# First pass of a four-layer graph network: one-hot TensorE columns in place of the duplicate search, which moves to the edge-filter stage

**Profiler page.** The page is one execution under the profiler, slowest core; times in us unless marked ns, Lnnn a source line. Parts: engine busy times, 40 slices in busy tenths (PEclk is TensorE's granted clock), DMA queues, the critical chain, the costliest instruction groups (busy, mean ns, idle before and its releaser), DMA issues. The chain is left out here.

```text
span 12390.0 us, 145860 instructions
## 1 busy us (share of the span) xinstructions
PE 7645.0 (62%) x31891; PEld 3827.4 (31%) x31891; DVE 5358.2 (43%) x12220; ACT 757.7 (6%) x1951; POOL 6718.0 (54%) x6467
## 2 busy tenths in 40 slices
PE   2000168878577775777747777577765777667774
PEld 1000057777422222222222222222222222222221
DVE  3333434444444443444434444344444444444444
ACT  1000011111300001000010000100001000000000
POOL 4666668888444445444454444545445444555445
PEclk7555567777788887888878888788877888778886
DMA  4333345555422222222222222222222222222223
GB/s 152 129 124 124 121 78 77 77 76 77 93 72 73 77 74 74 74 77 73 77 74 74 76 74 75 73 76 75 76 86 82 74 73 77 88 70 78 73 77 96
DMA packets 577190, 1037.11 MB, mean 84 GB/s; under 512 B 158085, under 2 KB 415697, under 8 KB 522771
## 3 DMA queue, kind: packets, MB, share of 16 engines
q0 software_dynamic: 299264, 420.06, 16.1%
q1 hardware_dynamic: 265409, 610.43, 13.9%
q10 hardware_dynamic: 12156, 3.38, 0.1%
HBM read 489.43 MB, written 552.42 MB: 84 GB/s over the span
## 5 line engine op out<-in xcount | busy, mean ns | idle before, releaser
L1015 POOL DMA_INDIRECT WORK<-table,stage x5152 | 4944.7, 960 | 4999.2 <-DVE WORK L1133 3224.5
L1207 PE MATMUL bank<-TF,XF 128*128 128x512 bf16 x14700 | 5043.5, 425 | 2143.0 <-DVE TF L1106 1442.4
L1106 DVE TENSOR_TENSOR TF<-AF,bank 128x3584 bf16<-128x3584 bf16 x1050 | 2117.8, 2017 | 3384.2 <-remote 2913.6
L1207 PE MATMUL bank<-TF,Z 128*128 128x512 bf16 x7350 | 3106.1, 423 | 358.3 <-issue 353.8
L1207 PEld LDWEIGHTS bank<-TF,XF 128*128 128x128 bf16 x14700 | 1521.7, 106 | 4486.4 <-issue 1698.6
L1399 POOL DMA_INDIRECT acc<-TOT,stage x832 | 1302.6, 1566 | 275.6 <-issue 201.9
L1133 DVE SCALAR_TENSOR_TENSOR WORK<-WORK,RESET 128x128 f32<-128x128 f32 x2928 | 1026.3, 351 | 752.9 <-DMA WORK<-table 403.3
L1207 PEld LDWEIGHTS bank<-TF,Z 128*128 128x128 bf16 x7350 | 786.4, 107 | 1493.9 <-issue 829.6
L1133 DVE SCALAR_TENSOR_TENSOR WORK<-WORK,KEEP 128x128 f32<-128x128 f32 x2296 | 803.9, 350 | 927.1 <-issue 465.8
L1184 PE MATMUL bank<-S,ones_bf 2*128 2x512 bf16 x208 | 125.1, 602 | 1165.6 <-DVE NR L1142 463.3
L1039 ACT COPY TOT<-bank 128x512 f32<-128x512 f32 x150 | 87.8, 585 | 8150.6 <-issue 4082.1
(11 more groups left out here) (254 smaller groups left out, 3667.9 us busy)
## 6 DMA issues: line engine op xcount, KB each, us to landing
run_rows<-WORK SPq DMA_DIRECT2D x357, 1024.0 KB
WORK<-table,stage POOLq DMA_INDIRECT x5152
WORK<-table ACTq DMA_DIRECT2D x4608, 0.5 KB
WORK<-table SPq DMA_DIRECT2D x4608, 0.5 KB
fill_rows<-Z SPq DMA_DIRECT2D x52, 1024.0 KB
WORK<-fill_rows SPq DMA_DIRECT2D x104, 512.0 KB
table<-TF SPq DMA_DIRECT2D x56, 384.0 KB
AF<-src_keys SPq DMA_DIRECT2D x150, 128.0 KB, 3.1
```

The source lines that it names most:

```text
L1015: pool.indirect_dma_start(RUN[:, b, k, :], None, table, table_row(table, stage[:, b, k:k + 1]))\
L1106: dve.tensor_tensor(OHOT[:, (h * CHUNKS + c) % 2, :, :].rearrange("p k (a e) -> p k a e", e=SPREAD), EKEYS[:, 1 - h, :].rearrange("p (a e) ...
L1207: i = nc.tensor.matmul(bank(2 + h)[:, 0:BATCH], PIECES[n][:, c * PART + k, :], OHOT[:, ((h + 1) * CHUNKS + c) % 2, k, :], start=c + k + n ...
```

**Timings so far.**

| what | before |
|---|---|
| time, median of 3 runs (lowest, highest) | 12375.73 us (12375.58, 12377.24) |
| time of the profiled execution | 12391.77 us |
| span of the profile | 12390.0 us |
| busy share PE, DVE, ACT, POOL | 62%, 43%, 6%, 54% |
| granted TensorE clock over the span | 0.762 |
| first pass | from about 180 to 1475 us |
| filter stage | from about 1.6 to 3.2 ms |
| six later passes | from about 3.35 to 12.3 ms, a new one starts about every 1.5 ms |
| splitting of the table ahead of the third pass (`L1078`, `L1095`) | ScalarE from 4857.41 to 4875.70 us, first scan of VectorE at 4875.82 us |

**Computes.**

```python
# layer 0: graph convolution after batch norm; layer 3: two of them
msg = H[src] * norm[:, None]
out = jax.ops.segment_sum(msg, dst, num_segments=n)
...
# layer 1: continuous filter, one 128x128 filter product for each edge
h = x @ W_in2f.T
Wij = smu(f_ij @ W_f1.T + b_f1) @ W_f2.T + b_f2
Wij = Wij * rcut_ij[:, None]
x_ij = h[idx_j] * Wij
agg = jax.ops.segment_sum(x_ij, idx_i, num_segments=h.shape[0])
...
# layer 2: four edge convolutions with a segment maximum
msg = diff @ tw.T + tb + phi[dst]
agg = jax.ops.segment_max(msg, dst, num_segments=x.shape[0])
```

**Patch.**

- The first pass takes the form of the six others: 4 of 32 columns from TensorE, one of 64 row by row, with the table split ahead of it. It clears `fill_rows` as before, from another tile of zeros. It now brings `X` and the table back at its end, as their tiles hold the pieces and the one-hot matrices; `X` is stored for that in the first block.
- The duplicate search leaves the first pass. In the filter stage the comparison that was made there anyway (`L1581`) also accumulates its row sums, one small operation per 4 columns picks the first of each set, and ScalarE writes the indices of 4 columns at a time in place of 16.
- In all passes the splitting goes group by group through PSUM, by other operations; the semaphores between stages are cleared by one instruction of SyncE in place of one for each on three engines.

```diff
-        split, reduced_once = sem("split"), sem("reduced_once")
+        split, rest, split_mid, split_low = sem("split"), sem("rest"), sem("split_mid"), sem("split_low")
...
-                    for s in cleared[0::3]:
-                        sp.sem_clear(s)
-
-                @block.scalar
-                def _(act):
-                    for s in cleared[1::3]:
-                        act.sem_clear(s)
-
-                @block.tensor
-                def _(pe):
-                    for s in cleared[2::3]:
-                        pe.sem_clear(s)
+                    sp.sem_clear(range(cleared[0].num, cleared[-1].num + 1))
...
+                dve.wait_ge(src_turned, 3 * TB)
+                st.then(dve.tensor_single_scalar(seg[:, 3:4], iota_p[:], float(N_PAD), ALU.add))
+                st.did(dve.tensor_scalar(SCAT[:], SRCF[:], seg[:, 3:4], None, ALU.subtract))
...
+                pool.iota(KEYS_I, [[P, NT], [0, SPREAD]], base=ONE, channel_multiplier=1)
...
+                sp.wait_ge(x_in, 32)
+                for g in range(NG):
+                    sp.dma_start(group_rows(x_rows, g), X[:, gsl(g), :]).then_inc(x_saved, 16)
...
+                sp.wait_ge(x_saved, 16 * NG)
...
-
-            if k == SOLO and not leaders:
+        def turns(k):
+
+            if k == SOLO:
                 return T // COLS - (ROUNDS - 1)
...
+
+            def rest_banks(g):
+
+                return products(g, 2 * (g % 3))
...
-                        if hybrid and (j % COLS >= OWN or j == SOLO) and not (first and j < COLS):
+                        if (j % COLS >= OWN or j == SOLO) and not (first and j < COLS):
...
-                body(0)
-                if not hybrid:
-                    act.addr_align(256, max_nops=8)
-                    with act.Fori(1, ROUNDS) as it:
-                        body(it)
-                    return
-                for n in range(3):
-                    for g in range(NG):
-                        wait(act, reduced_once, (n - 1) * NG + g + 1 if n else 0)
-                        act.copy(PIECES[n][:, gsl(g), :], TBL[:, gsl(g), :]).then_inc(split, 1)
+                for b in range(BUFS):
+                    indices(b, b)
+                for g in range(NG + 1):
+                    if g < NG:
+                        wait(act, split_low, g - 2)
+                        for t, n, ps in rest_banks(g):
+                            act.copy(ps, TBL[:, gsl(g, t, n), :])
+                        act.copy(PIECES[0][:, gsl(g), :], TBL[:, gsl(g), :]).then_inc(split, 1)
+                    if g > 0:
+                        act.wait_ge(rest, g)
+                        for t, n, ps in rest_banks(g - 1):
+                            i = act.copy(PIECES[1][:, gsl(g - 1, t, n), :], ps)
+                        i.then_inc(split_mid, 1)
...
-                if hybrid:
-                    st.did(dve.tensor_copy(bank(6)[:, 0:LOW * KW], KEYS[:, 0:LOW * KW]))
-                    st.did(dve.tensor_copy(bank(7)[:, 0:(CHUNKS - LOW) * KW], KEYS[:, LOW * KW:CHUNKS * KW]))
-                    st.join()
-                    for n in range(2):
-                        for g in range(NG):
-                            dve.wait_ge(split, n * NG + g + 1)
-                            dve.tensor_tensor(TBL[:, gsl(g), :], TBL[:, gsl(g), :], PIECES[n][:, gsl(g), :],
-                                              ALU.subtract).then_inc(reduced_once, 1)
-                    dve.wait_ge(split, 3 * NG)
+                if fill:
+                    dve.memset(blank, 0.0).then_inc(blanked, 1)
+                st.did(dve.tensor_copy(bank(6)[:, 0:LOW * KW], KEYS[:, 0:LOW * KW]))
+                st.did(dve.tensor_copy(bank(7)[:, 0:(CHUNKS - LOW) * KW], KEYS[:, LOW * KW:CHUNKS * KW]))
+                st.join()
+                for g in range(NG + 1):
+                    if g < NG:
+                        dve.wait_ge(split, g + 1)
+                        for t, n, ps in rest_banks(g):
+                            i = dve.tensor_tensor(ps, ps, PIECES[0][:, gsl(g, t, n), :], ALU.subtract)
+                        i.then_inc(rest, 1)
+                    if g > 0:
+                        dve.wait_ge(split_mid, g)
+                        dve.wait_ge(rest, g)
+                        for t, n, ps in rest_banks(g - 1):
+                            i = dve.tensor_tensor(PIECES[2][:, gsl(g - 1, t, n), :], ps,
+                                                  PIECES[1][:, gsl(g - 1, t, n), :], ALU.subtract)
+                        i.then_inc(split_low, 1)
...
-                        if leaders:
-                            q = j // QUAD
-                            if j % QUAD == 0:
-                                dve.wait_ge(spread, it * (SPAN // QUAD) + q + 1)
-                                wait(dve, compared, t - QUAD)
-                            dve.scalar_tensor_tensor(FT[:, 0, j % (2 * QUAD) * P:(j % (2 * QUAD) + 1) * P]
-                                                     if j % (2 * QUAD) < GROUP else NR[:, 0, 0, :],
-                                                     bank(q % 2)[:, j % QUAD * P:(j % QUAD + 1) * P],
-                                                     SRCF[:, ds(t, 1)], lower[:], ALU.is_equal, ALU.mult,
-                                                     accum_out=SCAT[:, ds(t, 1)]).then_inc(compared, 1)
...
-                if leaders:
-
-                    trash = G[:, :, :].rearrange("p a f -> p (a f)")[:, 0:T]
-                    st.then(dve.tensor_single_scalar(seg[:, 3:4], iota_p[:], float(N_PAD), ALU.add))
-                    st.did(dve.tensor_single_scalar(SCAT[:], SCAT[:], 1.0, ALU.is_equal))
-                    st.did(dve.tensor_scalar(trash, SRCF[:], seg[:, 3:4], None, ALU.subtract))
-                    st.join()
-                    st.then(dve.tensor_tensor(SCAT[:], SCAT[:], trash, ALU.mult))
-                    st.then(dve.tensor_scalar(SCAT[:], SCAT[:], seg[:, 3:4], None, ALU.add))
+                if fill:
+                    st.then(dve.memset(AF[:], 1.0))
...
-                        nc.tensor.matmul(bank(q % 2), ones_bf[:], SROW[:, c % 2, k * QUAD * P:(k + 1) * QUAD * P],
-                                         start=True, stop=True).then_inc(spread, 1)
-                if leaders:
-                    body(0)
-                    with pe.Fori(1, ROUNDS) as it:
-                        body(it)
-                    pe.wait_ge(compared, T)
-
...
-                if hybrid:
-                    pe.wait_ge(split, 3 * NG)
-                    gather_rows(1, 1, first=True)
-                    pe.addr_align(256, max_nops=8)
-                    with pe.Fori(1, ROUNDS) as it:
-                        for h in range(2):
-                            gather_rows(it * 2 + h, h)
-                    turn_rows(LAST, LAST % 2)
+                pe.wait_ge(split_mid, NG)
+                pe.wait_ge(split_low, NG)
+                gather_rows(1, 1, first=True)
+                pe.addr_align(256, max_nops=8)
+                with pe.Fori(1, ROUNDS) as it:
...
-                                load_src(c + 1, (b + 1) % 2)
-                            hold(sp, zeroed[b % 2], it * (8 * BUFS) + 16 * (b // 2))
+                        if fill:
                             hold(sp, reduced, c * HALF + HALF // 2)
-                            sp.dma_start(fill_view[:, ds(c * HALF * F, HALF * F)], zeros[:])\
+                            sp.dma_start(fill_view[:, ds(c * HALF * F, HALF * F)], blank)\
                                 .then_inc(zeroed[b % 2], 16)
...
-                        if hybrid and not last:
+                        if not last:
                             solo(it, b)
-                if leaders:
-                    load_src(0, 0)
-                else:
-                    load_keys(1, 1)
+                load_keys(1, 1)
+                if fill:
+                    sp.wait_ge(blanked, 1)
...
-        layer(False, idx_sum, post_gcn(None), True, [WT[:, 1, :]], (None, plain_rows), leaders=True,
-              scatter=True)
+        layer(False, idx_sum, post_gcn(None), True, [WT[:, 1, :]], (None, plain_rows), scatter=True,
+              back=("table", "x"))
...
                 def body(it):
                     for j in range(UNROLL):
                         h, a = j // HALF, j % ACCS
-                        if j % HALF == 0:
-                            hold(pool, staged, it * 2 + h + 1)
                         n = it * (16 * UNROLL // ACCS) + 16 * (j // ACCS)
...
                         wait(act, added[a], (n - 1) * 16)
+                    act.wait_ge(staged, n + 1)
                     act.copy(TOT[:, q % 2, :], bank(1)).then_inc(totalled, 1)
+
+                def indices(it, q):
+
+                    n = it * QI + q
+                    h, k = q // CQ, q % CQ * QUAD
+                    act.wait_ge(picked, n + 1)
+                    act.activation(stage[:, h, k:k + QUAD], pick[:, q % 4, :], ACT.Identity, bias=seg[:, 3:4])\
```

(99 more changed lines are left out.)

6 lines of the change are left out of this document (removed).

**Predicted.** It took the first pass's new form to be paced as the second pass, by scans, one-hot operations and waits. Terms 103, 10, 15, 5, 0 and minus 5 gave plus 128 us, taken as plus 114: 12490 us, range 12430 to 12550.

**After the run.** Run time stayed within half a per cent, up by 0.48%.

| what | before | after |
|---|---|---|
| time, median of 8 runs (lowest, highest) | 12374.41 us (12364.58, 12379.53) | 12433.14 us (12424.16, 12438.97) |
| ratio, 95% interval | | 1.0048 [1.0037, 1.0059] |
| span of the profile | 12390.0 us | 12442.1 us |
| granted TensorE clock over the span | 0.762 | 0.795 |

The kernel became 58.7 us slower; the profiled spans differ by 52.1 us. The slices of the page after, 311 us each, show the first pass (slices 2 to 5) with the look of the later ones: PE at 7, clock at 8.

The account below looks back on a forecast made before the run.

Parts of the forecast that it names:

- The first pass, slower by the pace of the later ones: First pass: 1.698 us a column as in the second pass, against 1.556; 832 columns, less about 15 us at ends, plus 103.
- the split and the clearing of `fill_rows`: First pass: table split ahead of it, partly hidden by early gathers, plus 10 us; clearing meeting the one-hot loads, plus 5.
- That relieving GpSimd and VectorE's search would not help, as they do not set the pace of the new form: First pass: relieving GpSimd and VectorE's search (0.345 us a column) does not touch what sets the new form's pace.
- That the old first pass was paced by gathers and scans: Old first pass: 448 gathers and 450 scans in 700 us set its pace, 1.556 us a column.
- Bringing X and the table back, plus 15 with the store of X: End of first pass and first block: bringing X and the table back, and storing X, together cost plus 15 us.
- The filter stage, minus 5: Filter stage: GpSimd's scatters set the pace, VectorE has room for row sums, and waits that go save 5 us.
- The new splitting of the table and the new clearing of the semaphores in all passes, zero: All passes: PSUM copies some 3 us longer each, 18 us of ScalarE saved, shorter semaphore clearing gives about as much back: zero.
- The strongest way to the other side, a first pass as long as before and a time of 12330 us: Without the search VectorE runs ahead in the first pass; filter stage loses 0.05 us a column; 12330 us; faster 0.10.

**Why the prediction was right in its direction, and about twice too large.**

The prediction was 12490 us, plus 114, from a first pass that grows; the measured change is plus 58.7 us. It said slower, which it is, and the time lies at the lower edge of its range.

**The main cause of the slowdown is the form that the first pass was given**, with 4 of 32 columns from TensorE and one of 64 fetched row by row. From its first gather to its last scan it took 1394.9 us in place of 1284.4, plus 110.5 us, and the way from there to the filter stage 14.9 us more. When the changed kernel had its first pass gather all columns again, it took 12212.71 us and that pass 1179.9 us: the TensorE and row-by-row columns cost 215.0 us, and moving the duplicate search away, with the loads and waits that served it, gave back 104.5 us of them.

**The first pass, slower by the pace of the later ones: right.** The forecast took 0.142 us a column from the two old passes and came, with the split and the clearing of `fill_rows`, to 118 us; measured 110.5. The clearing of `fill_rows` hardly counts: this pass takes 1394.9 us with it and the later ones 1392.8 to 1394.6 us without.

**That relieving GpSimd and VectorE's search would not help, as they do not set the pace of the new form: right, but what sets it was only partly seen.** The forecast named VectorE's waits ahead of its one-hot operations (they make the one-hot matrices that TensorE multiplies with), these operations themselves, and GpSimd's wait for scans. With TensorE's products cut to a third the pass still took 1378.8 us. With the row-by-row column gathered by GpSimd like the others it took 1270.0 us, and with both 1123.2 us. So the first limit is the column that SyncE and ScalarE fetch by 128 transfers of one row each: in one round of 64 columns SyncE's queue was busy with 32 of them for 25.67 us on end, ScalarE's with 48 for 48.55 us, and the key loads stand in the queue behind them; whether the landing of the rows or these queues count most was not parted. TensorE's products are the second limit, close behind: with the column gone two thirds of them are worth 146.8 us. The waits ahead of the one-hot operations are large, 549.7 us over the changed first pass, but 493.0 us of them came after TensorE's products had freed the one-hot buffer, by the semaphore updates in the trace. With the products cut to a third these waits fell to 215.3 us without the pass gaining more than 16.1 us. So they are real and not simply TensorE's time; what holds VectorE in them is open.

**That the old first pass was paced by gathers and scans: incomplete.** The same gathers without the search took 1179.9 us in place of 1284.4. TensorE's granted clock rose in that pass from 0.50 to 0.82 (500 to 1200 us), where TensorE was busy for 67.7 us before and for 505.1 us after.

**Bringing X and the table back, plus 15 with the store of X: the number came out, its parts did not.** The way from the last scan to the first scatter grew by 14.9 us. The transfers back, issued on SyncE's queue ahead of the last stores of the pass, cost more than that: GpSimd's first gather from the stored rows started 27.1 us behind the last scan, and 2.6 us before the change; with gathers alone and nothing to bring back it was 2.8 us. The rest of the way became 9.7 us shorter (175.7 us in place of 185.4), and it was 6.7 us shorter with the new clearing alone and 4.7 us with the new split alone. That the sum is near the forecast is partly luck. The store of X is hidden: the first pass began at 177.7 us, and at 178.1 us with the new clearing alone.

**The filter stage, minus 5: right in number, not for its reason.** GpSimd's scatters set its pace, and from first to last they took 1550.5 in place of 1555.6 us, although VectorE accumulates row sums there now. The forecast put this down to waits that go, but the idle time before a scatter stayed at 0.304 us. A scatter became 6 ns shorter (1559 in place of 1565 ns), which over 832 of them is 5.0 us; why, no run shows.

**The new splitting of the table and the new clearing of the semaphores in all passes, zero: this step failed.** The forecast counted the copies through PSUM as 3 us longer a pass and let the clearing pay for it. Instead the six later passes became 42.4 us shorter and the five gaps between them 10.0 us, and the first pass began 9.9 us earlier; this is for the most part what made the forecast about twice too large. With the new split alone the kernel before fell from 12385.61 to 12341.43 us and its later passes from 8404.1 to 8357.3 us; with the new clearing alone it fell to 12358.94 us. What the forecast took for the cost of the split, operations of ScalarE and VectorE ahead of the first scan, was small (this scan came 1.6 us later). What ran beside it was left out, though it stood in the trace of before: while VectorE subtracted with both operands in SBUF, a gather of GpSimd took 1.43 us for the most part, and elsewhere 0.95 us. With one operand in PSUM it stays at 0.95 us. That the new split brings the gain of some 8 us a pass is shown; by what way is open. The faster gathers account for about 4 us (12 gathers at 1280 in place of 951 ns), and the scans do not follow them: column 15 of the third pass was scanned 32.5 us behind the first gather before the change and 48.2 us after, and the loss came behind it, in one wait of VectorE of 33.51 us. The Trainium skill (GPSIMD Engine Reference, section 1, Specifications) says that GpSimd's SBUF interfaces are shared with VectorE and contend with its instructions of two SBUF inputs or in a two-port mode; the two splits here agree with it, 1280 ns and 951 ns a gather on average.

**The strongest way to the other side, a first pass as long as before and a time of 12330 us: it did not come about.** Its condition, VectorE running ahead without the search, was met only with gathers alone, where the pass fell to 1179.9 us. The 0.05 us a column that it took off the filter stage did not show either: that stage lost 5.1 us in 832 columns.

**What to carry to other kernels.**

Giving columns to more engines made this pass slower: before copying a form from one stage to another, compare the pace per column of the two in the same trace, and ask which of its parts is the limit, down to a single column of 64. Small transfers issued one by one occupy the queue that later, larger loads need, and transfers issued ahead of a pass's last stores hold up whoever waits for these (here by 24.6 us); look at the queue's own timeline, not only at the engines' busy time. A term that "only trades work" ahead of a loop is worth looking up: what runs beside it, and the order in which the loop behind it starts, can be worth more than its own operations. And a term that comes out right may do so by two errors: compare its parts as well.

**What was not expected of the hardware.**

- A transfer of one 512-byte row occupied the issuing queue for 0.8 us (32 rows in 25.67 us on SyncE) to 1.3 us (16 rows in 20.38 us) in one round of the changed first pass, on ScalarE for 1.0 us (48 rows in 48.55 us), and once, with TensorE multiplying by only one of the three pieces, for 2.2 us (16 rows in 35.12 us on SyncE).
- Waits of VectorE ahead of a one-hot operation end with GpSimd's gathers. In the first pass after, 43 such waits were longer than 6 us, and 41 of them, 413.3 us together, ended 3.1 to 4.0 us after the start of the last gather of a row of gathers. All 41 stand ahead of the third, sixth or seventh one-hot operation of a set of seven, where no load of keys is awaited, and the products that free the buffer had ended 7.0 to 13.0 us before. In the first lines below, from the timeline of the first pass after, VectorE's wait of 12.66 us ends so; in the second ones, from the timeline of the third pass before, VectorE had waited 33.51 us and TensorE, which was done by then, 26.01 us, while the timeline shows nothing but gathers. Without the row-by-row column only 16 of 48 such waits ended in that way, and with TensorE's products cut to a third none of 14. What holds VectorE back in them is open; no run here was aimed at it.

```profile
725.14 0.95 POOL L1020 DMA_INDIRECT WORK<-table,stage  x1 [0.30 <-issue]
726.39 0.94 POOL L1020 DMA_INDIRECT WORK<-table,stage  x1 [0.30 <-issue]
...
730.14 2.02 DVE L1118 TENSOR_TENSOR TF<-AF,bank 128x3584 bf16<-128x3584 bf16 x1 [12.66 <-remote]
```

```profile
4919.81 0.95 POOL L1015 DMA_INDIRECT WORK<-table,stage  x1 [0.30 <-issue]
4921.07 0.95 POOL L1015 DMA_INDIRECT WORK<-table,stage  x1 [0.30 <-issue]
4924.19 2.02 DVE L1106 TENSOR_TENSOR TF<-AF,bank 128x3584 bf16<-128x3584 bf16 x1 [33.51 <-remote]
...
4926.27 1.03 PE L1207 MATMUL bank<-TF,XF 128*128 128x512 bf16 x2 [26.01 <-DVE TF L1106]
```

- How the duplicate search slowed the old first pass by 104.5 us is open too: its own work on VectorE was 0.43 us a column with the read of the accumulator, beside 419.3 us of idle time of VectorE in 700; it also had key rows loaded, and spread by TensorE at a granted clock of 0.50.
